# Two graph layers, a routed expert layer and a sliced state-space layer on eight cores: front chain rebuilt, routed bias stacked in bf16, decay rows broadcast by DMA, stage orders renewed

### What is the reference?

```python
# layer 0: graph attention, then experts (E = 8, the best 2 are used, and one shared)
e = (Wh @ a1)[:, :, None] + (Wh @ a2)[:, None, :]
attention = softmax(where(adj > 0, e, -9e15))
x = x + elu(attention @ Wh)               # on layernorm(x)
shared = gelu(x @ W1s + b1s) @ W2s + b2s
mask = top-2 weights of softmax(x @ Wr), normalised
routed = sum_e mask_e * (gelu(x @ W1p[e] + b1p[e]) @ W2p[e] + b2p[e])
# layer 1: graph attention with leaky_relu, gelu; then slices and a state-space scan
w = softmax((x @ W_x.T + b_x) @ W_slice.T / temperature)       # 8 heads, 64 slices
tokens = (w.T @ fx) / (sum(w) + 1e-5)
dA = exp(dt * -exp(A_log));  h = h * dA_t + dt * B x           # forward and backward
y = rmsnorm((y + x_og * (x_og @ fcD.T + D)) * silu(z)) @ out_w.T
```

### What does the change do?

It has five parts and a new order.

1. *Front chain.* The mask is stored inverted (far), so that one subtraction gives negated scores, and their minimum is directly the negated maximum that exp needs (with scale -1). exp reads z itself; max(z, 0) is added to X in a stage of its own (B9); A11 is then min(exp, 1) - 1 and one addition. The second layernorm has statistics of its own. K1 is cut in two. The casts of the first two expert weights (W-0, W-1) go from VectorE to ScalarE, W-0 ahead of E6-0. SP loads less ahead of W-0, and X of group 1 right behind it (K5).
2. *P0* is four products of 128 rows with W_slice twice on a diagonal.
3. *Routed bias.* The weights per row are written three times (high, low, high) into mask3, transposed in bf16, and multiplied once with b2 stacked as high, high, low.
4. *Decay rows.* D3 is one product; DA one fp32 transpose; SP writes the result to DRAM and Db reads it back for each tile, each row of 1,024 values copied to 64 partitions by one transfer of 256 KB per graph. The scans read it from SBUF. Sa on TensorE, R6 and sel6 are gone, with their transfers.
5. *Orders* of all five engines are rewritten, in both parts: P5-0 and P5-1 move from the front to between the experts, A2' stands ahead of the casts behind A16, Ft-3' moves to the end.

```diff
-    "scalar": """K0 A3-0 A3-1 E6-0 A6-0 E6-1 A6-1 A7-0 A7-1 A10-0 A10-1 P5-0 A14-0 A14-1 P5-1 A15 A16 H-0 A3' H-1 H-2 E6'
-        A6' A7' A18 M0 P6-0 A10' H-3 H-4 H-5 A14' P2-0 A15' A16' H-6 H-7 H-8 P4-0 H-0' P5-2 H-1' A18' M0' P6-1
+    "scalar": """K0 A3-0 A3-1 W-0 E6-0 A6-0 E6-1 A6-1 A7-0 A7-1 A10-0 A10-1 W-1 A14-0 A14-1 A15 A16 H-0 A3' H-1 H-2 E6'
+        A6' A18 P2-0 M0 A7' P5-0 P6-0 A10' H-3 H-4 A14' H-5 A15' A16' H-6 H-7 P5-1 H-8 H-0' P5-2 A18' H-1' P5-3
...
-    "vector": """K0 A0-0 A0-1 A1-0 A1-1 A2-0 A2-1 K1 A4 A5-0 A5-1 W-0 A4' A7-0 A7-1 A9-0 A9-1 A11-0 A11-1 B11-0 B11-1
-        A12-0 A12-1 A13-0 A13-1 A0' A15-0 A15-1 A16 A1' W-1 W-2 A17 A2' L-0 P1-0 L-1 R-0 P1-1 A5' R-1 W-3 W-4 L-2
+    "vector": """K0 A0-0 A1-0 A0-1 A1-1 A2-0 K1-0 A2-1 A4 A5-0 A5-1 A7-0 A7-1 A0' A9-0 B9-0 A1' A9-1 B9-1 A11-0 B11-0
+        A12-0 A11-1 B11-1 A12-1 K1-1 A13-0 A13-1 A15-0 A15-1 A16 A2' A17 W-2 L-0 B2 R-0 P1-4 W-3 L-1 P1-0 P1-1
...
-    "sync": """K0 K1 W-0 K2 P0-0 P5-1 P5-0 P6-0 K3 W-2 W-1 W-3 P5-2 P1-0 W-4 P1-1 P5-3 P6-1 W-6 W-5 W-7 W-8 P6-2 P6-3""",
+    "sync": """K0 W-0 K5 K2 K1 W-1 K3 W-2 P5-0 P6-0 P0-0 W-3 W-4 W-5 P1-0 W-7 W-6 W-8 P5-1 P5-2 P5-3 P6-1 P6-3 P6-2""",
...
-                act.activation(A.ez[:, at, :], A.ez[:, at, :], ACT.Exp).then_inc(s.zexp, halves(h))
+                act.activation(A.ez[:, at, :], A.z[:, at, :], ACT.Exp).then_inc(s.zexp, halves(h))
...
+            def B9(g, h=None):
+                at, x = tiles_in(h), of_half(g, h)
+                dve.wait_ge(s.z, upto(g, h))
+                dve.scalar_tensor_tensor(X[:, x, :], A.z[:, at, :], 0.0, X[:, x, :], ALU.max, ALU.add).then_inc(s.relu, halves(h))
...
-                dve.scalar_tensor_tensor(A.z[:, at, :], A.z[:, at, :], 0.0, A.ez[:, at, :], ALU.max,
-                                         ALU.add).then_inc(s.elu, halves(h))
+                dve.tensor_scalar(A.ez[:, at, :], A.ez[:, at, :], 1.0, -1.0, ALU.min, ALU.add).then_inc(s.elu, halves(h))
                 dve.wait_ge(s.elu, upto(g, h))
-                dve.scalar_tensor_tensor(X[:, x, :], A.z[:, at, :], -1.0, X[:, x, :], ALU.add,
-                                         ALU.add).then_inc(s.x1, halves(h))
+                dve.wait_ge(s.relu, upto(g, h))
+                dve.tensor_tensor(X[:, x, :], X[:, x, :], A.ez[:, at, :], ALU.add).then_inc(s.x1, halves(h))
...
-                    last = pe.matmul(bC[:, tok(t)], m.maskT[:, tok(t)], m.b2[:], start=True, stop=True)
+                    last = pe.matmul(bC[:, tok(t)], m.maskT[:, tok(t)], m.b2_parts[:], start=True, stop=True)
...
+            def W(_g, e):
+                act.wait_ge(w_in[e % 2], 16)
+                act.copy(m.w_hi[:, e, :], m.w_stage[e % 2][:]).then_inc(k_.w_first, 1)
...
-    "sync": """Ft-0 Ft-1 Ft-2 Ft-3 Cs Ft-0' Ft-1' DA Cs' DA' Ft-2' Ft-3' Sg-0 Sg-1 Sg-2 Sg-3 Sg-0' Sg-1' Sg-2' Sg-3'""",
+    "sync": """Ft-0 Ft-1 Ft-2 Cs Ft-3 DA Db-0 Ft-0' Db-1 Db-3 Db-2 Cs' DA' Db-0' Sg-0 Ft-1' Db-1' Db-2' Db-3' Sg-1 Sg-2
+        Ft-2' Ft-3' Sg-3 Sg-0' Sg-1' Sg-2' Sg-3'""",
...
-                for d in range(2):
-                    last = pe.matmul(b_dA[d][:], m.sel6[:], m.R6[:, d * HEADS:(d + 1) * HEADS, t, :],
-                                     start=True, stop=True)
-                last.then_inc(s.dA_ps, 1)
...
-                dve.tensor_tensor_scan(m.F[:, 1:DI + 1], b_dA[0][:], m.delta[t % 2][0][:], 0.0, ALU.mult,
+                dve.tensor_tensor_scan(m.F[:, 1:DI + 1], m.dA_rows[t % 2][:, 0, :], m.delta[t % 2][0][:], 0.0, ALU.mult,
                                        ALU.add).then_inc(s.scf, 1)
...
+                rows = m.dA_dram[g].rearrange("b t d s -> (t d) b s")
+                sp.dma_start(rows, m.dAT[:].rearrange("p (b s) -> p b s", b=2)).then_inc(q.dA_out, 16)
+
+            def Db(g, t):
+                T = TPG * g + t
+                sp.wait_ge(q.dA_out, 16 * g + 16)
+
+                after(sp, s.scf, T - 1)
+                after(sp, s.scb, T - 1)
+                for b in range(2):
+                    row = m.dA_dram[g, b, t].rearrange("(o d) s -> o (d s)", o=1).to_broadcast([NODES, DTS * SLICES])
+                    sp.dma_start(m.dA_rows[t % 2][half_rows(b)].rearrange("p d s -> p (d s)"), row).then_inc(dA_in[t % 2], 16)
```

### What did one profiled run look like?

The page is one execution under the profiler, slowest core; times in us unless marked ns, Lnnn a source line. Parts: engine busy times, 40 slices in busy tenths (PEclk is TensorE's granted clock), DMA queues, the critical chain, the costliest instruction groups (busy, mean ns, idle before and its releaser), DMA issues. The chain is left out here.

```text
span 309.9 us, 7478 instructions; the slowest of 8 cores (304.8 to 309.9 us)
## 1 busy us (share of the span) xinstructions
PE 287.4 (93%) x2883; PEld 188.1 (61%) x2883; DVE 243.2 (78%) x606; ACT 200.5 (65%) x362; POOL 107.5 (35%) x124
## 2 busy tenths in 40 slices
PE   8889698799799999999699899999999999999996
PEld 3554466577377757886467556485655466766554
DVE  5586987998879868689988889975999985598520
ACT  1425996999879999999548357993245945223331
POOL 6152845065202100143433113247362135326220
PEclk9978999999799999999999999999999999999999
DMA  4884275423000000001002202231000000000033
GB/s 103 153 217 144 68 206 171 124 72 102 2 0 2 2 1 3 2 2 34 0 2 37 36 0 36 53 56 22 3 0 19 0 9 2 0 3 3 1 56 82
DMA packets 17512, 14.16 MB, mean 46 GB/s; under 512 B 12410, under 2 KB 14339, under 8 KB 17476
## 3 DMA queue, kind: packets, MB, share of 16 engines
q1 hardware_dynamic: 17476, 13.68, 18.3%
HBM read 10.69 MB, written 0.52 MB: 36 GB/s over the span
## 5 line engine op out<-in xcount | busy, mean ns | idle before, releaser
L700 ACT ACTIVATE g_hi<-banks,b 128x512 bf16<-128x512 f32 x72 | 51.2, 711 | 4.9 <-PE banks L580 4.7
L798 DVE TENSOR_TENSOR g_lo<-banks,g_hi 128x512 bf16<-128x512 f32 x72 | 46.2, 683 | 10.1 <-ACT banks L701 9.6
L701 ACT ACTIVATE banks<-banks,b 128x512 f32<-128x512 f32 x72 | 49.6, 689 | 0.0
L591 PE MATMUL banks<-w_hi,g_hi 128*128 128x128 bf16 x288 | 49.2, 219 | 0.4 <-DVE X L807 0.3
L592 PE MATMUL banks<-w_lo,g_hi 128*128 128x128 bf16 x288 | 49.2, 219 | 0.0
L593 PE MATMUL banks<-w_hi,g_lo 128*128 128x128 bf16 x288 | 49.1, 219 | 0.0
L578 PE MATMUL banks<-h2hi,w_hi 128*128 128x512 bf16 x72 | 27.9, 387 | 3.9 <-DVE g_lo L798 3.7
L479 POOL TENSOR_TENSOR w_lo<-w_stage,w_hi 128x1024 bf16<-128x1024 f32 x9 | 19.2, 2130 | 30.9 <-DVE w_hi L954 29.6
L591 PEld LDWEIGHTS banks<-w_hi,g_hi 128*128 128x128 bf16 x288 | 28.2, 98 | 2.6 <-issue 1.0
L592 PEld LDWEIGHTS banks<-w_lo,g_hi 128*128 128x128 bf16 x288 | 28.2, 98 | 1.5 <-issue 0.3
L593 PEld LDWEIGHTS banks<-w_hi,g_lo 128*128 128x128 bf16 x288 | 28.2, 98 | 0.0
(11 more groups left out here) (294 smaller groups left out, 721.8 us busy)
## 6 DMA issues: line engine op xcount, KB each, us to landing
w_stage<-in_experts SPq DMA_DIRECT2D x9, 512.0 KB, 6.2
inw_stage<-in_in_wT SPq DMA_DIRECT2D x4, 584.0 KB, 5.6
swT<-swp SPq DMA_DIRECT2D x32, 64.0 KB, 2.1
wo_stage<-in_hy_outT SPq DMA_DIRECT2D x4, 256.0 KB, 4.3
out_x<-X SPq DMA_DIRECT2D x8, 64.0 KB, 1.7
X<-in_x SPq DMA_DIRECT2D x2, 128.0 KB, 2.3
adj_a<-in_adj SPq DMA_DIRECT2D x1, 256.0 KB, 3.3
W_x<-in_W_x SPq DMA_DIRECT2D x1, 256.0 KB
```

The lines of the kernel that those rows point to most:

```text
L591: pe.matmul(out, m.g_hi[e % 3][:, k, tok(t)], m.w_hi[:, e, d], start=(k == 0), stop=False)
L700: act.activation(m.g_hi[e % 3][:, k, :], psH[k][:], ACT.Gelu, bias=bias)
L701: act.activation(psH[k][:], psH[k][:], ACT.Gelu, bias=bias).then_inc(c.gelu, 1)
L798: dve.tensor_tensor(m.g_lo[e % 3][:, k, :], psH[k][:], m.g_hi[e % 3][:, k, :], ALU.subtract).then_inc(p.lo, 1)
```

### How fast was the old version?

| | us |
|---|---|
| three runs | 310.75, 310.10, 313.64; median 310.75 |
| the profiled execution | 311.57 |
| its span on the slowest core (core 1) | 309.9 |
| spans of all cores | 304.8 to 309.9, granted clock 0.978 to 0.983 |
| busy: PE 287.4, DVE 243.2, ACT 200.5, POOL 107.5 | 93%, 78%, 65%, 35% of the span |

### Faster or slower?

Faster: a run takes 2.9% less time than it did.

The changed kernel takes 301.95 us (median of 4 runs, 301.18 to 303.07) against 310.84 for the kernel before in the same rounds: a ratio of 0.971, 95% interval 0.967 to 0.975. That is 8.9 us, where 11.1 were forecast. The profiled execution took 303.07 us, with a span of 301.2 on its slowest core.

A forecast was written before the change was run, and what follows sets the result against it. Bounds taken: latency chain in the front, three engines then TensorE and ScalarE in the experts, mostly TensorE afterwards. Terms -4.0 - 1.3 - 0.8 - 2.0 - 3.0 = -11.1 took 311.57 to 300.5, or 299.7 beside the median; range 293.5 to 307.

The forecast's parts named there:

- Up to the exponentials: Front: W-0's cast on ScalarE waits for its load until 10.1, E6-0 starts at 11.2 against 10.90: +0.3 us.
- From the exponentials to H-0: Front: shorter VectorE chain, last variance at 20.15, H-0 at 24.2 instead of 28.2: -4.0 us with the +0.3 in it.
- 0.7 to P0: Front, last variance to end of copies: of the earlier 3.2 us, 0.7 given to P0, which stood in TensorE's way.
- Rival (a): Front: W-0 lands as late as before, 13.36, E6-0 starts at 14.5, 3.3 later than forecast: 303.0 us; chance 0.12.
- To Y-0: Start of experts: A2' ahead of the casts, Y-0 7.75 us after H-0 instead of 9.05: -1.3 us.
- The bias: Routed bias: transposes and bias product in bf16 instead of fp32, -0.8 us in group 0, nothing counted in group 1.
- The stall at 77 us: Experts: splits between W-7 and W-8 end TensorE's wait and low clock; -2.0 us taken between 0 and -3.8.
- rival (c): Experts: ScalarE bounds them, so the stall's 2.0 and the bias's 0.8 are not won: 302.5 us; chance 0.10.
- Decay rows: Last part: eight pairs of products leave TensorE (4.25 us), rows come by broadcast transfers: -3.0 us, slower scans included.
- (b): Last part: port shared with GpSimd stretches all scans to 1.94 us, 3.5 lost instead of 3.0 won: 306.2; chance 0.10.
- (d): Last part: broadcast transfers slow; gain gone at L = 13 us a pair, 327 us at L = 16; chance 0.06.
- Stage orders: All engines' remaining reordering: counted 0, with 1 us either way, bounded by TensorE's 3.8 us idle in the tail.

The follow-up runs named there:

- run 5: Changed kernel plus six warming products ahead of A7-0 on TensorE, filling its idle stretch behind the exponentials: 302.58 us, ratio 0.978.
- run 10: Run 9 plus six warming products ahead of A7-0 on TensorE: 299.78 us, ratio 0.965.
- run 1: Changed kernel with the product K1-1 moved behind A15 on TensorE and its VectorE instructions behind A2': 302.61 us, ratio 0.974.
- run 6: Changed kernel with GpSimd's clearing of semaphores (Z0) moved ahead of P6-2, the last but one wo_lo: 300.05 us, ratio 0.967.
- run 9: Run 1 and run 6 together on the changed kernel (K1-1 later, Z0 earlier): 300.78 us, ratio 0.968.
- run 11: Changed kernel without most of GpSimd's last-part products (delta for tiles 0 and 1 alone, xd for tile 0; output stale): 299.82 us, ratio 0.968.
- run 12: Changed kernel's first part with the last part of the kernel before (decay rows by selector products, its stage orders): 305.8 us, ratio 0.984.
- run 2: Run 1 plus TensorE's slicing product P0-0 moved from ahead of A14 to behind H-0: 303.33 us, ratio 0.976.
- run 3: Changed kernel with ScalarE's cast W-0 moved from ahead of the first exponentials to behind A7-1: 304.31 us, ratio 0.979.
- run 4: Run 2 and run 3 together (P0-0 behind H-0, W-0's cast behind A7-1): 303.98 us, ratio 0.980.
- run 7: Run 1 plus ScalarE's cast W-0 between A7-0 and A7-1, and GpSimd's P0-0 ahead of its W-0: 302.33 us, ratio 0.975.

### Why was the prediction right or wrong?

**Up to the exponentials: the wait was right, its size a little too large.** W-0's cast began at 8.96 to 10.67 us, forecast 10.1, with a wait on the load of up to 3.35 us. E6-0 started at 10.06 to 11.62, 10.6 in the mean and 10.38 on the slowest core, forecast 11.2; that is 0.5 earlier than in the kernel before (11.1 in the mean), where +0.3 was forecast. What the wait does to TensorE was what I missed, in the next step.

**From the exponentials to H-0: wrong where it counts.** "The last variance is there at 20.15" holds (20.00 on core 5, against 21.36), and on six cores H-0 came at 23.5 to 25.3 us, forecast 24.2. At the full clock the step from the exponentials took 13.3 to 14.1 us, forecast 13.0. On cores 5 and 6 H-0 came at 28.3 and 27.8, after 17.9 and 16.2. The term that failed is the "0.7 to P0" with the warming products at their full-clock price: I took all of TensorE's front work in the new kernel at the full clock, though the earlier trace rows gave a mean clock of 0.88 there and the kernel before ran the matching products, from 19 to 22 us on, at the half clock on every core. The forecast counted neither that clock's return as a gain nor its loss as a risk. The wait of ScalarE leaves TensorE idle, the clock halves, and on core 5 P0-0 and the products around it take 3.5 us more on the path. Runs 5 and 10 bear the cause out: with the idle stretch filled, no core had H-0 after 25.9, and none had the half clock for more than 3.4 us, though ScalarE's wait was over 2 us on eight of the sixteen cores. In the traces of the six kernels that leave this stretch unfilled (the changed one and runs 1, 6, 9, 11, 12) it came to 6.8 or 10.2 us on eight of 48 cores. Rival (a) had the right place for this wait, but its mechanism, a load at 13.36, did not come; it was priced by delay, not by clock.

**To Y-0: right in where it ended, too large as a gain.** Y-0 came 7.6 us after H-0 (35.86 on the slowest core) against a forecast of 7.75, and H-1 waited 1.69 us for the gelus' splits, the wait named as late next. But the 9.05 it was counted from is that of core 1; over the eight cores of the kernel before the mean was 8.3 (7.7 to 10.0), so 0.7 us were won of the 1.3. **The bias:** bf16 products take 0.39 us for four instead of 1.15. From Y-0 to H-3 1.0 us was won, forecast 0.8, although TensorE waited 1.42 us there for ScalarE's copy of wh_a at 47.76, and 0.48 in the kernel before (core 1). Together that is 1.7 of the forecast 2.1 us, and the term that was too large is the 1.3.

**The stall at 77 us: right in size.** Nothing waits there now, and no core shows a lower clock between 80 and 140 us. From H-3 to the last expert product 1.7 us were won in the mean, forecast 2.0, and 4.3 on the profiled cores: the kernel before had lost the clock there on its slowest core alone (96.6 us from H-3 on, the others 92.7 to 94.9). No run puts the stall back, so that these 1.7 us are its end is argued, not shown. ScalarE is now full (55.7 of 56.7), so rival (c) names the next limit, but it did not take the gain.

**Decay rows: right.** 3.0 us by run 12, with the last part's orders in it, forecast 3.0. The broadcasts landed in 3.6 to 4.9 us on core 5 and in 6.2 at most on the others, forecast 6.2, and one scan alone waited, 0.98 us (0.8 to 1.8 over the cores): that of tile 0 of group 1, not that of tile 2 for which 1 to 2 us were feared. "4 or 5 of them, some 3 us of VectorE": five scans of 16, 3.3 us, and by run 11 GpSimd is their cause. Rivals (b) and (d) are excluded: the median scan took 1.2 us, and L was 6.2 at most.

**Stage orders: wrong.** Priced at 0, they cost 1.1 us at the border, by run 6 more with the clock lost behind it. The diff shows it: Z0 was given 13 more semaphores net and moved from ahead of two wo_lo to between them. I read GpSimd's order only for what moved in the front. A stage that shows as no busy time is not free for its queue.

The sum: 11.1 forecast, 8.9 in the mean of the cores. Of the 2.2 missing, 1.1 are the border, 0.4 the ramp, 0.3 the front, 0.3 the experts and the rest the last part. The time of 301.95 lies 2.2 above the forecast 299.7 and inside its range. On the slowest core alone the sum is made otherwise: front 0.0, ramp 2.5, experts 4.3, border −1.1, last part 3.0. That its total, 8.7 by the spans, is so close to the mean's is chance: each kernel's slowest core had lost its clock, but in another place.

What stays open: why six more products on TensorE put 0.6 to 0.9 us between the longest span and the program's time (runs 5 and 10), and why they lengthened the last part in run 5 and not in run 10. How much of the front's 3.7 us is the clock that most cores kept is open too. And no run keeps every core at the full clock through the front.

### What carries over to other kernels?

On a program of eight cores, read the milestones of all cores before explaining the slowest: here the mean followed the forecast in most steps while the slowest core told another story. Filler work on TensorE in a chain of latencies is not only harmless, it held the clock here (run 2 without it, run 5 with more), so shortening the chain or moving a product out of it must be priced at both clock levels and with its cover counted; four orders that shortened the chain (runs 2, 3, 4, 7) all came out slower or equal. And look at what a queue does without being busy, such as clearing semaphores, when a stage of it comes last before a border.

### What was not expected of the hardware?

TensorE's clock fell after quite short idle times, of 1.75 to 3.3 us in a partly idle front, while it stayed after the 0 to 1.67 us of the other cores. The other traces blur that bound. In the six kernels with this stretch unfilled it stayed on all 21 cores with less than 1.4 us ahead of A7-0 and fell on all 11 with 1.97 us or more, but of the 16 between (1.40 to 1.80) it fell on ten. With the stretch filled it fell on five cores behind 0.74 to 1.13 us. In run 7 it fell after two waits of 1.35 and 0.50 us, and on core 6 of run 2 it stayed after 1.34 and 0.50. Once fallen it doubled the products behind (0.43 us apart instead of 0.21) for up to 10 us, with TensorE busy nearly all the while. Clearing 51 semaphores on GpSimd took 3.6 us, 71 ns each, as did each of the 38 in the kernel before. And eight cores with the same program end up to 5 us apart in one execution; what differs first is when loads land (W-0's cast at 8.96 to 10.67 us), and the clock multiplies it.
